# Cross-attention on one core: the order of TensorE's work in a slot of two heads

## The edit

The two waits that the transposes need (`norm_done`, from Pool, and `at_wait`, for the copies of the transposes before) stand ahead of the scores, not between the scores and the small product. The small product (Z or Y) stands behind the transposes, not ahead of them. The transposes, the small products and the number of all instructions are as before, and so are all the other engines.

```diff
--- before.py
+++ after.py
@@ -1249,6 +1249,12 @@
 
             def slot(it, k, first, last):
                 q, hh = divmod(k, 8)
+                t = k - TURN
+                turn = t % 2 == 0 and (not first or t >= 0) and t < 16
+                if turn:
+                    pe.wait_ge(norm_done, it * 16 + (t + 2))
+                    if not first or t >= 2:
+                        at_wait(pe, it, t - 2)
                 if k < 16 and hh % 2 == 0:
 
                     pe.wait_ge(c_split, it * 2 + (q + 1))
@@ -1262,17 +1268,7 @@
                                                r(rows(y, d)[:, q, hh // 2, ib * P:(ib + 1) * P]), r(rows(c, d)[:, q, :]),
                                                start=n == 0, stop=n == 2)
                     mm.then_inc(sim_ready, 1)
-                t = k - TURN
-                if t % 2 == 0 and (not first or t >= 0) and t < 16:
-                    pe.wait_ge(norm_done, it * 16 + (t + 2))
-                    if not first or t >= 2:
-                        at_wait(pe, it, t - 2)
-                if k < 16 and hh % 2 == 0:
-                    if hh in Z_AT:
-                        z_piece(it, q, Z_AT.index(hh))
-                    if hh in Y_AT and not (last and q == 1):
-                        y_piece(it + q, 1 - q, Y_AT.index(hh), True)
-                if t % 2 == 0 and (not first or t >= 0) and t < 16:
+                if turn:
                     for d in range(2):
                         for jb in range(2):
                             for ib in range(2):
@@ -1281,6 +1277,11 @@
                                     mm = pe.transpose(psA[half][:, at:at + HD], rows(E, half)[:, (t + d) % RE, ib, jb * P:(jb + 1) * P],
                                                       rows(ident, half)[:, half * HD:(half + 1) * HD])
                     mm.then_inc(t_psum, 1)
+                if k < 16:
+                    if hh in Z_AT:
+                        z_piece(it, q, Z_AT.index(hh))
+                    if hh in Y_AT and not (last and q == 1):
+                        y_piece(it + q, 1 - q, Y_AT.index(hh), True)
                 a = k - ADD
                 if a % 2 == 0 and (not first or a >= 0) and a < 16:
                     at_wait(pe, it, a)
```

## What the kernel has to compute

```python
q = jnp.einsum('oc,bcn->bon', Wq, x)                 # x: (32, 64, 256)
kv = jnp.einsum('oc,bcm->bom', Wkv, context)
k, v = jnp.split(kv, 2, axis=1)
q, k, v = (split_heads(q), split_heads(k), split_heads(v))
sim = jnp.einsum('bhdi,bhdj->bhij', q, k)            # 256 x 256 per head
attn = jax.nn.softmax(sim, axis=-1)
out = jnp.einsum('bhij,bhdj->bhid', attn, v)
out = jnp.transpose(out, (0, 1, 3, 2)).reshape(b, HIDDEN, -1)
out = jnp.einsum('oc,bcn->bon', Wout, out) + bout[None, :, None]
```

## Baseline

| | |
|---|---|
| median of 3 runs | 1335.85 us |
| profiled execution | 1338.96 us, span 1337.2 us |
| mean granted TensorE clock | 0.84 |
| TensorE matmul busy | 1114.1 us (83%) |
| VectorE busy | 794.0 us (59%) |
| Pool busy | 620.3 us (46%) |
| ScalarE busy | 573.5 us (43%) |

### One profiled run, no edit

One profiled execution on the slowest core, in us unless ns is written; L12 is line 12 of the kernel. 1 busy time (PEld: TensorE's weight loads), 2 busy tenths in 40 slices (PEclk: granted clock), 3 DMA queues, 4 the chain that ended last, 5 costly groups with the idle time before them and its releaser, 6 DMA issues. The chain is left out here.

```text
span 1337.2 us, 30726 instructions
## 1 busy us (share of the span) xinstructions
PE 1114.1 (83%) x11184; PEld 838.1 (63%) x11184; DVE 794.0 (59%) x1778; ACT 573.5 (43%) x1695; POOL 620.3 (46%) x820
## 2 busy tenths in 40 slices
PE   5993778888885649999999999998546999999994
PEld 3451556666662436666666666665545888888883
DVE  1377564445537557777777778777445444444445
ACT  1540111111100138888888888887411222222222
POOL 2133865656306227877778777876545100000000
PEclk8986575757655759999999999999557999999997
DMA  3000000000002030000000000000600000000001
GB/s 94 0 0 1 1 2 2 3 2 2 2 1 67 1 102 26 16 24 16 20 20 16 24 16 24 16 16 2 125 9 0 1 1 1 1 0 0 1 1 63
DMA packets 41678, 24.04 MB, mean 18 GB/s; under 512 B 22784, under 2 KB 41536, under 8 KB 41600
## 3 DMA queue, kind: packets, MB, share of 16 engines
q1 hardware_dynamic: 41600, 22.96, 6.5%
HBM read 16.66 MB, written 2.10 MB: 14 GB/s over the span
## 5 line engine op out<-in xcount | busy, mean ns | idle before, releaser
L1375 POOL TENSOR_TENSOR E<-E,RI 128x512 f32<-128x512 f32 x256 | 263.6, 1040 | 99.6 <-DVE RI L1431 99.2
L1294 PE MATMUL psU<-AT,Z 128*64 128x256 f32 x1024 | 138.7, 391 | 9.1 <-DVE x L1427 8.9
L1868 DVE TENSOR_TENSOR HT<-SG,e 128x512 f32<-128x512 f32 (+1 forms) x68 | 46.7, 687 | 157.3 <-PE e L1782 149.2
L1835 ACT ACTIVATE SG<-e 128x512 f32<-128x512 f32 (+1 forms) x68 | 40.7, 598 | 216.2 <-PE e L1782 216.2
L1457 POOL MEMSET ln3eps<- 128x1 f32 x1 | 0.1, 98 | 278.9 <-POOLq L1757 278.9
L1305 DVE COPY AT<-psA 128x512 f32<-128x512 f32 x128 | 88.5, 692 | 61.3 <-PE psA L1281 60.4
L1798 PE MATMUL e<-down_parts,HH 128*128 128x256 f32 (+1 forms) x544 | 108.9, 283 | 0.7 <-DVE HL L1847 0.7
L1782 PE MATMUL e<-XTH,UH 128*128 128x512 f32 (+1 forms) x256 | 102.0, 399 | 1.7 <-PEq L1580 1.6
L1782 PE MATMUL e<-XTH,UL 128*128 128x512 f32 (+1 forms) x256 | 101.0, 395 | 0.0
L1782 PE MATMUL e<-XTL,UH 128*128 128x512 f32 (+1 forms) x256 | 100.3, 392 | 0.0
L1281 PEld LDWEIGHTS psA<-ident,E 64*128 64x128 f32 x2048 | 73.6, 139 | 33.0 <-issue 23.1
(11 more groups left out here) (330 smaller groups left out, 3400.9 us busy)
## 6 DMA issues: line engine op xcount, KB each, us to landing
x_tok<-in_x_dram SPq DMA_DIRECT2D x2, 2048.0 KB, 8.2
XX<-x SPq DMA_DIRECT2D x64, 64.0 KB, 2.0
CC<-in_ctx_dram SPq DMA_DIRECT2D x64, 64.0 KB, 2.1
up_raw<-in_L_ffn_w_up_dram SPq DMA_DIRECT2D x8, 512.0 KB, 4.7
down<-in_L_ffn_w_down_dram SPq DMA_DIRECT2D x1, 2048.0 KB, 8.7
out_dram<-x SPq DMA_DIRECT2D x4, 512.0 KB, 4.2
nm_w<-in_L_attn_nm_w_dram SPq DMA_DIRECT2D x2, 128.0 KB, 5.0
WKV<-in_L_xattn_Wkv_dram SPq DMA_DIRECT2D x1, 256.0 KB, 3.2
```

Source lines behind the costliest of these rows:

```text
L1294: mm = pe.matmul(rows(psU, d)[:, :], Z[:, qa % 2, jb, h * HD:(h + 1) * HD], AT[:, (a + d) % RA, jb, :], start=ha == 0 and jb == 0, stop=ha ...
L1375: pool.tensor_tensor(E[:, k % RE, :, :], E[:, k % RE, :, :], RI[:, k % RE, :].unsqueeze(2).broadcast_to((P, 2, NKEY)), ALU.mult).then_inc( ...
L1835: act.activation(SG[0:rows(c), c % 2, :], bk[2 * (c % 2)][P - rows(c):P, :], ACT.Silu).then_inc(sg_ok, 1)
L1868: dve.tensor_tensor(h, SG[0:rows(c), c % 2, :], bk[2 * (c % 2) + (c < NC)][0:rows(c), :], ALU.mult)\
```

## Expected

The prediction took TensorE's own order to set the pace, busy 95.90 of 100 us, with the copy's loop now lengthening slots. 1335.85 + 11.5 gave about 1347.5 us, between 1338 and 1360.

## On the chip

The edit cost 1.7% of the run time.

The changed kernel takes 1356.84 us (median of 4 runs, 1352.1 to 1371.4) against 1335.82 us before: a ratio of 1.017, 95% interval 1.0126 to 1.0215. That is 21 us slower. The profiled execution took 1371.4 us, its span is 1369.7 us.

The account below looks back on a forecast made before the run.

Parts of the forecast that it names:

- a loop through ScalarE's copy: Slots hh 0 and 2: next scores wait for ScalarE's copy, 3.40 us against 3.22, about 0.18 us more each.
- the last two slots: Slots hh 4 and 6: together stay as long as they are, with the value product waiting for VectorE's output sums.
- The small product's 0.31 us wait: Slot hh 6: the small product's 0.31 us wait for VectorE goes, but turns into more wait of the value product.
- Pool's wait was put at nothing for the whole batch: Scores at 721.04: Pool's norm ends 0.79 us too late, mostly covered by earlier transposes and longer slots.
- the sum of 11.5: Attention, 32 batches: 64 slots grow by 0.18 us each, 11.5 us slower in all.
- The other side of the forecast: Loop costs little, 0.31 us won at hh 6 in 32 batches: about 1326 us; faster by over 0.5% had chance 0.08.

## Looking back

### Why the direction was right and the size too small

**The main cause.** The forecast was 1347.5 us, 11.5 us slower than before (1335.85 + 11.5 is, more exactly, 1347.35). The kernel is 21 us slower (1356.84 against 1335.82 us, ratio 1.017), because two waits that belong to the transposes, one for the copies of the transposes before and one for Pool's normalised scores, now hold the next scores. A batch of eight heads is four slots of two heads, named here by their first head hh = 0, 2, 4, 6. The scores are the start of the chain of maxima, exponentials, normalisation and copies, so a wait ahead of them for the end of an earlier round closes loops that were open. With the new order of the products but both waits left behind the scores, the kernel took 1324.88 us, 11 us less than before. With the wait for the copies of the transposes put ahead as well it took 1352.15 us, with Pool's wait in its place 1341.77 us. So by itself the copies' wait costs 27 us and is the larger part, Pool's costs 17 us. In the traced attention, which the clock behind it doesn't touch, the order alone took 418.8 us, the copies' wait added 24.0, Pool's 16.4, and both together 40.8 (459.6), the sum of the two. Against the kernel before, at 430.2 us, that leaves 29.4 us of loss.

**Right: a loop through ScalarE's copy.** The forecast was that scores, maxima, exponentials, copy and the next scores would take 3.40 us, made of 3.33 read from the trace and 0.07 estimated, where TensorE's own slot was 3.22. No row stood behind the 0.07. The change's first three slots take 3.39, 3.44 and 3.44 us; with this wait alone ahead they take 3.44 to 3.48 us, and the scores start 0.10 us behind the copy's recorded end in the changed kernel (718.00 to 718.10) and 0.19 us with this wait alone ahead (706.04 to 706.23). The forecast put the loop in the slots with hh 0 and 2: in the changed kernel they are 0.11 and 0.21 us longer than before, 10 us in 32 batches where 11.5 were forecast. The slot with hh 4 grows too, by 0.21 us, but with the copies' wait alone the slot with hh 6 gives this back.

**Right, but only while Pool's wait was out of it: the last two slots.** The prediction said that the slots with hh 4 and 6 together would stay as long as they are, 7.19 us, because the value product waits for VectorE's output sums in any order. With the order alone they took 7.20 us, with the copies' wait 7.22 us. The small product's 0.31 us wait did turn into a longer wait of the value product, 0.87 us in the mean with the order alone where it was 0.27.

**The step that failed: Pool's wait was put at nothing for the whole batch.** The prediction looked at it at the scores of hh 6 and expected the earlier transposes and longer slots to hide most of it there. There it held: in the changed kernel the listed waits of these scores name ScalarE's copy and never Pool, while with both waits ahead and the old order of products they waited for Pool, 0.85 us in the mean, and the slot before them took 4.15 us and not 3.44. But the prediction did not look at the next slot, hh 0. Its scores now wait for the normalised heads 4 and 5, and Pool gets to head 5 only after VectorE has done the output sums and one more reciprocal. The trace of before already had it:

```profile
724.05 1.08 PE L1294 MATMUL psU<-AT,Z 128*64 128x256 f32 x8 [0.34 <-DVE x L1427]
724.18 1.04 POOL L1375 TENSOR_TENSOR E<-E,RI 128x512 f32<-128x512 f32 x1 [0.71 <-DVE RI L1431]
...
725.06 0.38 PE L1261 MATMUL psS0x<-CHI,YH 64*128 64x256 f32 x1
```

Pool's product ends at 725.22, 0.16 us after these scores had started. In the changed kernel VectorE's maximum over the scores of hh 6, its output sums and the reciprocal for head 5, then Pool's product and the held scores, read:

```profile
711.44 0.67 DVE L1415 TENSOR_REDUCE NM<-psS2x 128x2 f32<-128x512 f32 x1
712.15 0.48 DVE L1425 SCALAR_TENSOR_TENSOR x<-psU,bout,x 64x256 f32 x1
712.66 0.42 DVE L1428 TENSOR_TENSOR x<-x,psU 64x256 f32 x1
713.12 0.17 DVE L1432 RECIPROCAL RI<-RS 128x2 f32<-128x2 f32 x1
...
713.36 1.04 POOL L1376 TENSOR_TENSOR E<-E,RI 128x512 f32<-128x512 f32 x1 [0.71 <-DVE RI L1432]
...
714.75 0.35 PE L1267 MATMUL psS0x<-CHI,YH 64*128 64x256 f32 x1 [0.43 <-POOL E L1376]
```

The scores start 0.35 us after Pool's recorded end (714.40) in one batch and 0.54 us after it in the next, in turn. An estimate from these rows is that the scores of hh 0 come 0.5 to 0.7 us late, 0.16 us for Pool's end and the rest for the time behind it; what fills that time the traces don't show. In the changed kernel hh 4 and 6 together take 7.78 us. With Pool's wait moved behind the scores in the slot with hh 0 and nothing else, they fell to 7.24 us, a batch from 14.60 to 14.15 us, and the time from 1366.6 to 1353.4 us on the same chip (at like clock 13.8 us less). 0.45 us times 32 batches is 14.4 us that the sum of 11.5 did not have.

**What the sum had otherwise.** A batch grew from 13.69 to 14.60 us, 0.91 us, or 29 us in 32 batches, and the attention in the trace grew by 29.4 us. Of it, 0.45 are Pool's wait at hh 0, and the rest, 14.15 - 13.69 = 0.46 us or 14.7 us in all, is what the loop and the smaller waits cost: 3 us above the forecast of 11.5. The forecast left out that the new order makes TensorE's own slot shorter, 3.09 us for 3.22; with both waits behind the scores the whole order is worth 11 us. In the slots that the loop holds this changes nothing, since the loop and not TensorE's own work sets their length. The other side of the forecast, 10 us faster, had the size of that gain but another source: it named the small product's wait of 0.31 us in the slot with hh 6, and what the order wins comes from the slots with hh 0 and 2.

**Why 1356.84 us lay in the range of 1338 to 1360 all the same.** That is partly luck. The attention costs 29 us, but the four timed runs were only 21 us slower in the median. Two of them, at 1352.1 and 1352.3 us, had the higher mean clock, 0.853, and a repetition of the same kernel had a median of 1366.6 us, which is outside the range. One execution of that repetition, of 1349.6 us, was traced: its attention took 457.8 us as against 459.6, but in the 100 us behind it the granted clock was 0.76 and not 0.59, and the part behind the attention was 14.7 us shorter. What decides when TensorE gets 2.4 GHz back there stays open.

### What to carry to other kernels

A wait that is moved ahead of independent work in an in-order stream does not only start that work later: ask whether the thing waited for descends from the same work one round earlier, and if so add up the whole loop, in every slot of the period and not only in the one where the wait looked long. Check every producer against the new place of its wait, with its recorded end and some room for the time until the waiter goes on, which was 0.05 to 0.54 us in these traces. To keep an order of work that helps, leave its waits where the data is needed: the same order with the waits behind the scores was 11 us faster than before, and with them ahead 21 us slower.

### What the runs showed of the hardware

- TensorE's slot lost 0.13 us (3.22 to 3.09) when work with the same tile of the array (64\*128) was put side by side, with the same matmuls in it. That the tile is the cause isn't shown.
- Where the trace names Pool as what held the scores, they started 0.35 or 0.54 us after Pool's recorded end in the changed kernel (714.40 to 714.75, 728.73 to 729.27), but 0.05 us after it at hh 6 with Pool's wait alone ahead (706.46 to 706.51). Behind ScalarE's copy it was 0.10 us in the changed kernel (718.00 to 718.10), in some slots 0.28.
- The same program at the same work was granted 0.59 or 0.76 of TensorE's full clock in the 100 us behind the attention, and took 1371.4 or 1349.6 us; from 600 to 900 us, within the attention, both had 1.00.
